# First image of a vision-transformer block brought in as contiguous rows and placed on chip; a sum evacuation moved behind the last gate

**Profiler page.** How to read it: one execution, slowest core, us unless ns; L and a number is a source line. 1 busy time by engine, 2 the same in 40 slices (tenths; PEclk the granted TensorE clock), 3 DMA queues, 4 the chain that set the end, 5 groups by cost and what they waited for, 6 DMA issues and landing times.

```text
span 4234.8 us, 76027 instructions
## 1 busy us (share of the span) xinstructions
PE 3804.9 (90%) x26064; PEld 2277.8 (54%) x26064; DVE 3471.1 (82%) x5739; ACT 2912.1 (69%) x5917; POOL 1320.9 (31%) x1072
## 2 busy tenths in 40 slices
PE   5998989989898998989999898998989899898974
PEld 1655646556464655646455464655646465564653
DVE  5888979798897878979788897979879788897972
ACT  3867758586785867768586785857768586775842
POOL 1022415233151422405242141523405142241426
PEclk9999999999999999999999999999999999999986
DMA  5110303012030300302021030200203021020001
GB/s 96 24 24 11 55 16 61 23 34 49 6 64 16 60 24 15 61 10 55 20 38 37 5 56 14 54 20 11 53 9 54 14 43 26 4 51 14 19 22 30
DMA packets 175287, 137.65 MB, mean 33 GB/s; under 512 B 78463, under 2 KB 153675, under 8 KB 174920
## 3 DMA queue, kind: packets, MB, share of 16 engines
q0 software_dynamic: 44560, 79.86, 10.7%
q1 hardware_dynamic: 129830, 52.75, 5.1%
q10 hardware_dynamic: 530, 0.18, 0.0%
HBM read 91.45 MB, written 60.40 MB: 36 GB/s over the span
## 4 chain that ended last, share of the span: by engine, by line
PE 56%; DVE 25%; ACT 9%; issue 8%; POOL 1%; DMA 1%; DVEq 0%; POOLq 0%; ACTq 0%
PE ps L740 17%; PE ps L712 15%; DVE att L1431 6%; PE ps L589 5%; DVE att L1429 4%; PE ps L603 4%; PE ps L689 4%; PE ps L677 3%; ACT att L1011 2%; DVE flat L1163 2%; PE ps L769 2%; PE ps L618 2%; ACT th L903 2%; ACT att L1008 2%; PE ps L797 2%
## 5 line engine op out<-in xcount | busy, mean ns | idle before, releaser
L1431 DVE TENSOR_TENSOR att<-att 128x785 f16<-128x785 f32 x1600 | 1552.1, 977 | 151.7 <-ACT att L1011 89.0
L1011 ACT ACTIVATE att<-ps 128x785 f32<-128x785 f32 x1600 | 1328.7, 832 | 171.1 <-PE ps L712 125.7
L740 PE MATMUL ps<-att,v 128*128 128x393 f16 (+1 forms) x6400 | 1340.3, 332 | 67.5 <-DVE att L1431 33.4
L712 PE MATMUL ps<-kA 128*128 128x393 f16 (+1 forms) x3200 | 1058.8, 331 | 26.1 <-ACT att L1011 19.2
L712 PE MATMUL ps<-kB,kA 128*128 128x393 f16 (+1 forms) x3200 | 1057.6, 330 | 0.0
L551 POOL DMA_INDIRECT out_dram<-fo,fidx x560 | 679.4, 1213 | 1093.6 <-DVE fo L1477 841.3
L740 PEld LDWEIGHTS ps<-att,v 128*128 128x128 f16 x6400 | 601.8, 98 | 578.0 <-DVE att L1431 92.8
L539 POOL DMA_INDIRECT expert_records<-rec,slot x400 | 485.9, 1215 | 1212.0 <-DVE slot L1334 1095.0
L1429 DVE CAST att<-att 128x785 f16<-128x785 f32 x1008 | 590.9, 586 | 94.3 <-ACT att L1011 53.3
L1008 ACT ACTIVATE att<-ps 128x785 f16<-128x785 f32 x592 | 493.7, 834 | 141.0 <-PE ps L712 133.3
L903 ACT ACTIVATE th<-ps,b2c 128x784 f32<-128x784 f32 x320 | 286.8, 912 | 267.9 <-PE ps L604 146.1
(11 more groups left out here) (190 smaller groups left out, 3646.1 us busy)
## 6 DMA issues: line engine op xcount, KB each, us to landing
frec<-expert_records SPq DMA_DIRECT2D x70, 528.0 KB, 3.8
xpa<-in_x_dram POOLq DMA_DIRECT2D x32, 784.0 KB
xpb<-in_x_dram POOLq DMA_DIRECT2D x32, 784.0 KB
out_dram<-rec SPq DMA_DIRECT2D x16, 768.0 KB
out_dram<-fo,fidx POOLq DMA_INDIRECT x560
expert_records<-rec,slot POOLq DMA_INDIRECT x400
expert_records<-fillrec POOLq DMA_DIRECT2D x1, 2112.0 KB, 15.4
att<-in_L_ffn_w_dram SPq DMA_DIRECT2D x2, 512.0 KB
```

What stands on the lines that cost most here:

```text
L712: last = nc.tensor.matmul(dst, kA[:, P * m:P * m + P], keys[:, u * UQ + off:u * UQ + off + n], start=keys is kA, stop=keys is kB)
L740: last = nc.tensor.matmul(dst, v3[:, m, 0:2 * D], part[:, k % HR, off:off + n], start=m == 0 and part is eh, stop=m == NT - 1 and part is el)
L1011: nc.scalar.activation(e32[:, g % ER, :], pair(2 * (g % 2)), ACT.Exp, scale=float(D) ** -0.5, accum_out=rs[:, m, u:u + 1]).then_inc(s_exp, 1)
L1431: nc.vector.tensor_tensor(el[:, g % HR, :], e32[:, g % ER, :], eh[:, g % HR, :], ALU.subtract).then_inc(s_el, 1)
```

**Starting point.**

| what | value |
|---|---|
| median of three runs | 4240.88 us (4240.38 to 4243.77) |
| time of the profiled execution | 4236.56 us |
| its span | 4234.8 us |
| TensorE matmul busy | 3804.9 us, 90% |
| VectorE busy | 3471.1 us, 82% |
| ScalarE busy | 2912.1 us, 69% |
| GpSimd busy | 1320.9 us, 31% |
| chain that ended last | PE 56%, DVE 25%, ACT 9%, issue 8%, DMA 1% |

**Computes.**

```python
t = _unfold3x3(x)                                     # [B, 3136, 576]
h1 = relu(t @ W1 + b1)
s = sigmoid(h1 @ W2 + b2)
h = (t * s) @ W3 + b3
h = concatenate([cls_tok, h], axis=1)                 # 3137 tokens of 64
h = h + softmax(ln(h) @ ln(h).T / 8) @ ln(h)
# per token of ln(h): argmax expert, its place within the capacity, relu MLP 64-256-64,
# times the probability of the expert
h = h + ffn(ln(h))
```

**Patch.** The first image is loaded twice (once for each half of the partitions) instead of four times, into `raw`, a view of the record buffer, in a top part of 30 rows and a rest of 26. Each partition's part is one contiguous run. SyncE and ScalarE issue these loads. ScalarE and VectorE then copy them into the padded tiles, top parts first. The loads of the other weights wait until the rest has landed, and the fill of the record table waits for the other weights. TensorE starts on the top parts. Separately, in chunks 1 to 3 of every image, `sums_out` of the chunk before is called behind all gates instead of behind gate 3, and in chunk 2 it stands behind two router evacuations and the copy into `rec16`.

```diff
--- before.py
+++ after.py
@@ -129,6 +129,8 @@
     TURN_PART = (0, 1, 2, 2)
     LATE_TURN = {3: 1, 9: 2, 10: 3}
     KEYS_AT = {8: 4, 16: 8}
+    TOP = 4 * CROWS + 2
+    ROWS = (slice(0, TOP), slice(TOP, H))
     HIGH_AT = {1: 1, 7: 2}
 
     EARLY_CONV = {STEPS - 3: 0, STEPS: 1}
@@ -293,6 +295,7 @@
                 flat[:, 1700:1700 + (NT - 16) * D].rearrange("p (t d) -> p t d", d=D))
 
 
+        raw = rec[:, :, :].rearrange("p t c -> p (t c)")[:, 0:HW].rearrange("p (h w) -> p h w", w=W)
         w2f = flat[:, 600:600 + TAPS * C]
         b2f = flat[:, 1200:1200 + TAPS]
         clsr = flat[0:1, 1220:1220 + C]
@@ -322,6 +325,10 @@
         s_dq = sem("vector_place_chain")
         s_df = sem("vector_expert_chain")
         s_pad = sem("image_loaded")
+        s_raw = [sem("first_image_top_loaded"), sem("first_image_rest_loaded")]
+        s_bord = sem("image_borders_cleared")
+        s_xv = sem("first_image_placed_by_vector")
+        s_xs = sem("first_image_placed_by_scalar")
         s_conv = sem("conv_done")
         s_h1 = sem("h1_ready")
         s_z2 = sem("tap_logits_ready")
@@ -393,6 +400,20 @@
             load(dst[C:P, 3:KT - 1, :], src[:, 7:8, :])
 
 
+        def load_raw(eng, half):
+
+            for part, rows in enumerate(ROWS):
+                eng.dma_start(raw[C * half:C * half + C, rows, :],
+                              x[0:1, :, rows, :].rearrange("a c h w -> (a c) h w")).then_inc(s_raw[part], 16)
+
+        def place_raw(copy, which, half, part):
+
+            r = ROWS[part]
+            dr, dc = ((1, 1), (0, 1), (1, 1), (1, 0))[2 * which + half]
+            return copy((xpa, xpb)[which][C * half:C * half + C, r.start + dr:r.stop + dr, dc:dc + W],
+                        raw[C * half:C * half + C, r, :])
+
+
         @block.sync
         def _(sp):
             n = [0, 0]
@@ -410,10 +431,12 @@
             b2v = b2.rearrange("(c k) -> c k", k=TAPS)
 
             load_taps(load, w1p, w1v)
+            load_raw(sp, 0)
             for a in range(2):
                 load(b1c[C * a:C * a + C, :], b1.rearrange("(c a) -> c a", a=1))
                 load(w2f[C * a:C * a + C, :], W2)
                 load(b2f[C * a:C * a + C, :], b2v)
+            sp.wait_ge(s_raw[1], 32)
             for a in range(2):
                 load_later(gwf[D * a:D * a + D, :], gate_w)
             load_later(gbr[:, :], gate_b.partition_broadcast(P))
@@ -489,6 +512,7 @@
                 for rows, cols in ((slice(0, 1), slice(0, PW)), (slice(H, PH), slice(0, PW)),
                                    (slice(0, PH), slice(0, 1)), (slice(0, PH), slice(W, PW))):
                     link(nc.gpsimd.memset(t[:, rows, cols], 0.0))
+            pool.sem_inc(s_bord, 1)
             for t, v in ((ident, 0.0), (fold, 0.0), (tri, 1.0), (valid, 1.0),
                          (pastend, 0.0), (oldest, float(-N))):
                 link(nc.gpsimd.memset(t[tuple(slice(None) for _ in t.shape)], v))
@@ -515,9 +539,9 @@
                                 allow_small_or_imprecise_dtypes=True))
             nc.gpsimd.tensor_copy(ident16[:, :], ident[:, :]).then_inc(s_cst, 1)
             pool.wait_ge(s_cst, 1)
-            load_image(0)
             link(nc.gpsimd.memset(fillrec[:, :], 0.0))
             link(nc.gpsimd.memset(fillrec[:, COL_ID:COL_ID + 1], float(PAST_END)))
+            pool.wait_ge(s_w, 16 * OTHER_LOADS)
             pool.dma_start(recs.rearrange("(p r) c -> p r c", p=P),
                            fillrec[:, :].unsqueeze(1).broadcast_to([P, FT, REC])).then_inc(s_fill, 16)
 
@@ -719,7 +743,7 @@
                         turn(b, LATE_TURN[g])
                     if more and g in EARLY_CONV:
                         if EARLY_CONV[g] == 0:
-                            pe.wait_ge(s_pad, (b + 1) * PADS + PADS)
+                            pe.wait_ge(s_pad, b * PADS + PADS)
                         conv(b + 1, EARLY_CONV[g])
                     if more and g == EARLY_LOGITS:
 
@@ -816,13 +840,16 @@
                 t = b + 1
                 if tok and not post:
 
-                    pe.wait_ge(s_pad, t * PADS + PADS)
+                    pe.wait_ge(s_xv, 1)
+                    pe.wait_ge(s_xs, 3)
                     conv(t, 0)
                     conv(t, 1)
                 for c in range(NCP):
                     if tok and c == 0:
                         if not post:
                             tap_logits(t, 0)
+                            pe.wait_ge(s_xv, 3)
+                            pe.wait_ge(s_xs, 5)
                         conv(t, 2)
                     if post and c == 0:
                         fold_context(b)
@@ -879,10 +906,16 @@
                 n[0] += 1
                 act.dma_start(dst, src).then_inc(s_wt, 16)
 
+            load_raw(act, 1)
             load_taps(load, w3p, W3.rearrange("(c k) o -> c k o", k=TAPS))
             load(b3r[:, :], b3.partition_broadcast(P))
             load(clsr, cls_tok.rearrange("a b d -> (a b) d"))
             assert n[0] == SCALAR_LOADS, n
+            act.wait_ge(s_bord, 1)
+            for part, views in enumerate((((0, 1), (1, 0), (1, 1)), ((1, 0), (1, 1)))):
+                act.wait_ge(s_raw[part], 32)
+                for which, half in views:
+                    place_raw(nc.scalar.copy, which, half, part).then_inc(s_xs, 1)
 
             def relu(t, c):
                 act.wait_ge(s_conv, t * NCP + (c + 1))
@@ -957,14 +990,14 @@
                         if not tok:
                             last_group(0, 0)
                     if tok and c:
-                        tap_gates(t, c, range(3, 4))
-                        sums_out(t, c - 1)
-                        tap_gates(t, c, range(4, KT))
+                        tap_gates(t, c, range(3, KT))
                     if post and c == 2:
                         router_evacuate(b, 0)
                         router_evacuate(b, 1)
                         act.wait_ge(s_xn2, b + 1)
                         nc.scalar.copy(rec16[:, :, 0:D], sqr).then_inc(s_rh, 1)
+                    if tok and c:
+                        sums_out(t, c - 1)
                     if post and c == 2:
                         router_evacuate(b, 2)
                         router_evacuate(b, 3)
@@ -1075,6 +1108,9 @@
             clear((w2p, 0.0), (b2c, 0.0))
             link(nc.vector.memset(w1p[C:P, KT - 1, :], 0.0))
             link(nc.vector.memset(w3p[C:P, KT - 1, :], 0.0))
+            dve.wait_ge(s_bord, 1)
+            dve.wait_ge(s_raw[0], 32)
+            place_raw(nc.vector.tensor_copy, 0, 0, 0).then_inc(s_xv, 1)
             dve.wait_ge(s_wt, 16 * TOKEN_LOADS)
             w2v = w2f.rearrange("p (c k) -> p k c", k=TAPS)
             for rows, kts, taps_ in ((slice(0, C), slice(0, 3), slice(0, 3)), (slice(C, P), slice(0, 3), slice(3, 6)),
@@ -1084,6 +1120,9 @@
                 link(nc.vector.tensor_scalar(b2c[rows, kts], b2f[rows, taps_], 0.5, None, ALU.mult))
             nc.vector.tensor_scalar(w3p[:, :, :], w3p[:, :, :], 0.5, None, ALU.mult).then_inc(s_wp, 1)
             dve.wait_ge(s_wp, 1)
+            dve.wait_ge(s_raw[1], 32)
+            place_raw(nc.vector.tensor_copy, 0, 0, 1).then_inc(s_xv, 1)
+            place_raw(nc.vector.tensor_copy, 0, 1, 1).then_inc(s_xv, 1)
             clear((bias_first, 0.0), (bias_last, 0.0))
             link(nc.vector.tensor_copy(bias_first[:, :], b3r[:, :]))
             link(nc.vector.tensor_copy(bias_first[0:1, :], clsr))
@@ -1092,6 +1131,8 @@
             link(nc.vector.memset(sums[:, N:NP], 0.0))
             clear((gw, 0.0), (ones16, 1.0), (ones3, 1.0), (segmul, 1.0), (tot, 0.0), (seen, 0.0), (fb2p, 0.0), (zero, 0.0),
                   (ej, 0), (fbias, 0.0), (em, 0.0))
+            dve.wait_ge(s_xv, 3)
+            dve.wait_ge(s_xs, 5)
             link(nc.vector.memset(rec[:, :, 2 * D:REC], 0.0))
             link(nc.vector.memset(ctxT[:, NU * UQ:NP], 0.0))
             link(nc.vector.memset(segmul[:, :, 0:1], 0.0))
```

**Predicted.** The prediction took the start to be bound by the first image's loads, with VectorE setting the pace in the mix. From 4240.9 us, minus 18.5 (start) and 0.6 (table load), sum copies zero, gave 4221.8: predicted 4222 us, range 4214 to 4231.

**Effect.** Faster: a run takes 0.53% less time than it did.

The changed kernel took 4217.67 us (median of 5 runs, 4217.40 to 4218.36) beside 4240.38 us for the kernel before (median of 5 runs; the 4240.88 at the top is the median of three of them): a ratio of 0.9947, 95% interval 0.9933 to 0.996. The prediction was 4222 us, with a range of 4214 to 4231.

What follows compares the result with a forecast made beforehand.

Steps and rivals of the forecast that it cites:

- The first image bounds the start: Start: TensorE's first matmul waits until 37.06 us for four image loads; it moves to near 18.6, minus 18.5 us.
- Rate of the transfer: Image loads at the start: 3.1 MB moved at about 178 GB/s; the new 1.6 MB take about 9 us at that rate.
- Token weights behind the image, packing 6.1 us: Start: token weights arrive at about 12.5 us instead of 9.30; VectorE's packing takes 6.1 us, ending near 18.6.
- Placement hidden behind the packing: Start: ScalarE's three top copies, at most 2.1 us each from near 9 us, end by about 15.5, ahead of the packing.
- Table load of 1.28 us, half counted: ScalarE at the start: its table load likely moves off the path with the early copies; half counted, minus 0.6 us.
- The other weights land in time: Start: the other weights have about 25 us to land before VectorE asks for them, which should do.
- The moved sum copies are worth nothing: Chunks of every image: moving the sum copies counts zero, give or take 4 us over 16 images.
- the stated way: Mix: chunk 2's gain is eaten; in chunk 3 tokens are turned some 3 us later, while VectorE sets the pace.
- The way to the other side that the prediction named: The 3 us delay the next attention on every image, 48 us, about 4270 us; slower by over 0.2%: 0.05.
- The sum: Whole kernel: 18.5 us from the start plus 0.6 from the table load, taking 4240.9 to 4221.8 us.

**Why the prediction was right, and which terms were off.**

The main cause of the measured 22.7 us (4240.38 to 4217.67) is that TensorE's first matmul no longer waits for 3.2 MB of image in strided rows, issued late by GpSimd and mixed with other weights: it starts at 16.58 us instead of 37.06. With the new start and the sum copies where they were before, the kernel took 4217.69 us beside 4238.62 for the kernel before, the ratio 0.9951 against 0.9947 for the whole change.

**The first image bounds the start: right.** In the kernel before, the wait ended with the last image load at 37.06 us. How much of the 20.5 us belongs to what was measured piece by piece. With the image moved a second time into spare space the first matmul came at 24.57, so halving the bytes is worth 8.0 us. With the same bytes in rows of 224 bytes it came at 19.72, so the contiguous runs are worth 3.1 us. In the kernel before, holding the other weights back moved it from 37.06 to 33.36, 3.7 us; but an execution with the same start as the kernel before had it at 38.68, so this piece is known only to some 1.6 us. Issuing the same four strided loads from SyncE and ScalarE from 3.5 us on, and not from GpSimd at 8.67, with the other weights held back in both, brought the whole image in at 27.89 instead of 33.24 us; the first matmul moved less, to 31.21, as the token weights behind the image landed late. The pieces were measured from different sides and need not add up, and what the order of the token weights and the packing are worth was not split off.

**Rate of the transfer: somewhat low, in effect harmless.** The prediction took 178 GB/s and 3.1 MB from the kernel before (the four loads are 3.2 MB) and a landing near 9 us for the top parts. Contiguous runs moved at 213 GB/s (3.5 to 11.5 us), rows of 224 bytes at 154 to 158. The top parts were used from 10.3 us, 1.3 us later than assumed. The Trainium skill, in the page DMA: Bandwidth & Descriptors, section Specifications, gives 512 bytes as the smallest transfer for line rate; 158 against 213 GB/s agrees in direction: the slower loads are those in rows of 224 bytes.

**Token weights behind the image, packing 6.1 us: the mis-sized term.** Their arrival was put at 12.5 us; it was 13.97. The packing was carried over from before at 6.1 us; it took 2.5 (13.97 to 16.47). In the kernel before, GpSimd issued the four image loads from 8.67 to 14.83 us, and four of VectorE's nine packing operations each took 0.7 to 1.0 us longer beside it, the copies of 128x192 among them (1.10 and 1.28 us). In the changed kernel, with no DMA of GpSimd in that stretch, such a copy took 0.38. When the kernel before got its four strided loads issued by SyncE and ScalarE instead, it took 0.38 us too. So the 3.6 us were not VectorE's work but its waiting beside GpSimd's issue. The Trainium skill, in the page SBUF — State Buffer, section SBUF: two separate sides, says that VectorE in its two-port mode and GpSimd share a port pair as an exclusive lock, and that DMAs issued by GpSimd need it for their descriptors; the 1.10 and 0.38 us agree with that, though no row here shows the lock itself. The two errors, 1.5 us too early and 3.6 us too long, made the predicted start 18.6 us where it was 16.58; that they partly cancelled was luck.

**Placement hidden behind the packing: right, but only just.** ScalarE's top copies took 1.59 us each, below the bound of 2.1, but began at 11.61 behind a table load of 1.28. The third ended near 16.4 and the packing at 16.47. A faster packing would have gained next to nothing.

**Table load of 1.28 us, half counted: it left the path whole.** It runs at 10.31 us in the changed kernel, and the first ReLU starts 5.51 us after the first matmul (22.09 against 16.58), where it was 6.31 (43.37 against 37.06). The difference is 0.8 and not 1.28 since the first convolution took 5.41 instead of 4.93 us. By ScalarE's first tanh gate (27.15 instead of 48.43 us) the gain was 21.3 us, against 19.1 predicted.

**The other weights land in time: right.** VectorE used them at 31.82 us, straight after its fourth product; the record fill, which waits for them, was issued at 26.08.

**The moved sum copies are worth nothing: right, and by the stated way as far as was measured.** Moved alone in the kernel before, they gave 4239.51 us beside 4238.62, ratio 1.0004 (0.9995 to 1.0013). TensorE waited 60.2 us instead of 14.5 for them, in front of the turn of the tokens (its transposes of the finished chunk), 16 times. The way to the other side that the prediction named, these 3 us passing through on every image for 4270 us, did not come: TensorE catches up before VectorE needs most of the result. VectorE's own wait for the turned tokens grew by 8.7 us in all (32.8 to 41.5), so a cost of a few us over the 16 images, inside the interval of the ratio, is not excluded. In the second image of the changed kernel, VectorE's products of the last chunk at 317.17 and 324.78 us are both 20.79 us ahead of their places in the kernel before, on either side of the longer wait.

The sum was 19.1 us and the medians say 22.7. The trace has 2.2 us of the difference at the first gate (21.3 us); the rest, 1.4 us, is inside the interval of the ratio (17 to 28 us). The measurements do not tell 19.1 from 22.7 us: the spans of the two profiled executions differ by 19.2 us (4234.8 and 4215.6), and the start of the kernel before scatters by 2.1 us at the first gate.

**What to carry to other kernels.**

When the first transfer bounds the start, count its bytes first: an image that is needed in four shifted copies should be loaded as few times as the partitions allow, in long runs, and be copied on chip by engines that idle at that time. Then look at what ends the wait next, because small weights behind a large transfer, and the engine that packs them, become the new limit, and their durations must not be carried over from a stretch in which another engine disturbed them. A wait that grows by 46 us on the busiest engine need not cost anything that can be measured (here the ratio was 1.0004) if another engine sets the pace around it: read the release times on the pacing engine, not the idle time of the busy one.

**What the hardware showed that was not expected.**

- While GpSimd issued four image loads, four of VectorE's packing operations beside it each took 0.7 to 1.0 us longer: as many operations as loads, and not always the same ones. In the kernel before all four were copies (128x192 elements in 1.10 and 1.28 us instead of 0.38, 128x128 in 1.24 instead of 0.28, 128x64 in 1.22 instead of 0.22). With the other weights held back, the second copy of 128x192 took its 0.38 us, and three TENSOR_SCALAR were held up in place of copies (0.16, 0.16 and 0.33 us undisturbed):

```profile
8.67 3.35 POOL L481 DMA_DIRECT2D xpa<-in_x_dram  x2 [0.32 <-POOL ident L517]
9.18 1.23 DVE L1085 COPY w2p<-flat 128x192 f32<-128x192 f32 x1 [6.70 <-DMA flat<-in_L_tok_b_dram]
...
10.64 0.38 DVE L1085 COPY w2p<-flat 128x192 f32<-128x192 f32 x1
11.05 0.94 DVE L1086 TENSOR_SCALAR b2c<-flat 64x3 f32<-64x3 f32 x1
12.01 2.96 POOL L481 DMA_DIRECT2D xpb<-in_x_dram  x2
...
12.33 1.13 DVE L1086 TENSOR_SCALAR b2c<-flat 64x2 f32<-64x2 f32 x1
...
13.93 1.16 DVE L1087 TENSOR_SCALAR w3p<-w3p 128x320 f32<-128x320 f32 x1
```

- Loads of many 224-byte rows hold up the queue that issues them: with four such loads on SyncE and ScalarE, a bias load of under 1 KB behind two of them took 10.25 us to issue; behind half as many rows (the changed kernel with rows of 224 bytes) it took 2.42, and behind contiguous runs 0.60.
- A start that comes earlier can be paid back by TensorE's clock. With the other weights held back, the first matmul came 3.7 us earlier, and the first gate 1.4 us earlier, as the second convolution fell on a stretch with a granted clock of 0.58 (1.2 GHz for most of it) where the kernel before had 1.00. With the strided loads issued early as well, the clock fell in the same way (0.59 over 38.8 to 43 us), and 5.9 us became 3.3. Why these two fell and the changed kernel did not is not shown.
- The order of the work moves the clock as well. The rows below (window, length, busy times of the five engines, granted clock, DMA share, GB/s) are the same two stretches at and behind the end of the second image's mix, set to the same distance from VectorE's last product in each kernel: the kernel before, the kernel before with the sum copies moved, the new start with the sum copies as before, and the changed kernel. With the copies moved, TensorE does its matmuls there in one block; the granted clock was 0.94 and 0.92 in the first stretch and 0.51 and 0.52 in the second. With the old order it was 0.50 and 0.72, then 0.76 and 1.00, so the order is not the only thing that moves it.

```profile
344.00:350.00 6.00, 5.21 (x26) 2.41 (x27) 5.60 (x9) 3.12 (x4) 0.00 (x0) 0.50 0.01 1
355.00:362.00 7.00, 5.18 (x32) 3.24 (x33) 6.81 (x11) 5.98 (x11) 0.00 (x0) 0.76 0.00 0
```

```profile
345.60:351.60 6.00, 5.15 (x39) 2.33 (x35) 5.60 (x9) 4.24 (x6) 0.00 (x0) 0.94 0.01 1
356.60:363.60 7.00, 5.21 (x28) 3.36 (x29) 6.79 (x12) 5.09 (x9) 0.00 (x0) 0.51 0.00 0
```

```profile
324.50:330.50 6.00, 4.93 (x29) 2.55 (x30) 5.60 (x9) 3.65 (x5) 0.00 (x0) 0.72 0.01 1
335.50:342.50 7.00, 5.21 (x42) 3.42 (x43) 6.79 (x12) 7.00 (x13) 0.00 (x0) 1.00 0.00 0
```

```profile
323.20:329.20 6.00, 5.15 (x38) 2.38 (x34) 5.60 (x9) 4.20 (x6) 0.00 (x0) 0.92 0.01 1
334.20:341.20 7.00, 5.15 (x27) 3.32 (x28) 6.83 (x11) 5.09 (x9) 0.00 (x0) 0.52 0.00 1
```

  In the changed kernel the first exponential of the following attention is 22.2 us ahead of its place in the kernel before (329.44 against 351.65), and the fifth 20.3 (341.31 against 361.62), where VectorE's last product was 20.8 ahead: what the attention gained at its first step was gone at its fifth.
